# x, context and output laid out with one DRAM run for each partition, and the gate load moved behind the second quarter's stacking transfers

**Trace summary.** How to read it: one execution, slowest core, us unless ns; L and a number is a source line. 1 busy time by engine, 2 the same in 40 slices (tenths; PEclk the granted TensorE clock), 3 DMA queues, 4 the chain that set the end, 5 groups by cost and what they waited for, 6 DMA issues and landing times.

```text
span 182.8 us, 3998 instructions; the slowest of 8 cores (179.0 to 182.8 us)
## 1 busy us (share of the span) xinstructions
PE 165.5 (90%) x1375; PEld 134.8 (74%) x1375; DVE 132.9 (73%) x351; ACT 117.9 (64%) x302; POOL 100.0 (55%) x138
## 2 busy tenths in 40 slices
PE   7869668999999888989999999999898999999972
PEld 6758456767877666757789788878686888988861
DVE  0699745988887979898596478877879967465651
ACT  2666544976875566546587967676763567786780
POOL 4634512686099587614257466668624355575652
PEclk9999987999999999999999999999999999999999
DMA  5854944343723800000000000000000100000001
GB/s 134 184 146 112 225 146 110 86 113 72 277 55 75 283 4 4 2 4 2 4 2 0 0 0 4 2 0 4 0 0 2 57 0 4 0 0 2 4 0 59
DMA packets 10748, 9.95 MB, mean 54 GB/s; under 512 B 1808, under 2 KB 10320, under 8 KB 10320
## 3 DMA queue, kind: packets, MB, share of 16 engines
q1 hardware_dynamic: 9232, 8.68, 17.5%
q10 hardware_dynamic: 1496, 1.02, 2.0%
HBM read 5.99 MB, written 0.52 MB: 36 GB/s over the span
## 4 chain that ended last, share of the span: by engine, by line
PE 60%; DVE 14%; DMA 8%; ACT 7%; POOL 4%; issue 3%; SPq 1%; POOLq 1%; ACTq 1%; DVEq 0%
PE pY L1003 11%; PE pV L920 5%; DMA stacks<-split 4%; PE pS L877 4%; PE pT L906 4%; PE pV L1003 3%; PE pX L800 3%; PE pH L990 3%; PE pU L992 3%; PE pH L992 3%; PE pH L991 3%; PE pU L990 3%; PE pU L991 3%; DMA xl<-x_dram 2%; PE pT L905 2%
## 5 line engine op out<-in xcount | busy, mean ns | idle before, releaser
L481 POOL TENSOR_TENSOR xw<-qr,xw 128x512 f32<-128x512 f32 x18 | 23.3, 1292 | 17.1 <-ACT qr L592 9.2
L481 POOL TENSOR_TENSOR xw<-kr,xw 128x512 f32<-128x512 f32 x17 | 21.8, 1285 | 18.6 <-ACT kr L592 15.9
L1003 PE MATMUL pY<-w_d,xn1T 128*128 128x128 f32 x216 | 28.8, 276 | 0.8 <-ACT kr L594 0.8
L1003 PEld LDWEIGHTS pY<-w_d,xn1T 128*128 128x128 f32 x216 | 27.5, 191 | 2.8 <-issue 1.4
L676 DVE TENSOR_REDUCE mx<-pS 128x4 f32<-128x512 f32 x32 | 21.9, 685 | 9.9 <-PE pS L877 9.9
L780 DVE SCALAR_TENSOR_TENSOR th<-th,pH 128x512 f32<-128x512 f32 x27 | 18.4, 682 | 12.6 <-ACT th L576 12.2
L536 ACT ACTIVATE PT<-pT 128x512 f32<-128x512 f32 x32 | 19.1, 596 | 9.4 <-PE pT L906 9.2
L576 ACT ACTIVATE th<-pH 128x512 f32<-128x512 f32 x27 | 16.4, 608 | 10.4 <-PE pH L992 10.4
L592 ACT ACTIVATE qr<-pY,comb 128x128 f32<-128x128 f32 x64 | 18.3, 374 | 6.4 <-PE pY L1003 6.4
L786 DVE SCALAR_TENSOR_TENSOR xn1T<-th,pU 128x512 f32<-128x512 f32 x27 | 18.5, 687 | 2.6 <-PE pY L1003 1.7
L877 PE MATMUL pS<-stacks 120*128 120x128 bf16 x128 | 12.8, 223 | 4.4 <-DMA stacks<-split 3.1
(11 more groups left out here) (183 smaller groups left out, 416.8 us busy)
## 6 DMA issues: line engine op xcount, KB each, us to landing
stacks<-split SPq DMA_DIRECT2D x20, 128.0 KB
gate_raw<-gate_dram SPq DMA_DIRECT2D x1, 1152.0 KB, 9.6
up_raw<-up_dram SPq DMA_DIRECT2D x1, 1152.0 KB, 8.5
w_d<-down_dram SPq DMA_DIRECT2D x1, 1152.0 KB, 6.0
xl<-x_dram SPq DMA_DIRECT2D x4, 128.0 KB, 4.5
stacks<-split ACTq DMA_DIRECT2D x4, 128.0 KB
ctxs<-ctxT_dram SPq DMA_DIRECT2D x1, 480.0 KB, 8.8
stacks<-bias_rows_dram SPq DMA_DIRECT2D x3, 128.0 KB
```

The source lines that it names most:

```text
L481: pool.tensor_tensor(so_far, yw[i % 2], so_far, ALU.add).then_inc(s.acc_ok, 1)
L1003: last = pe.matmul(Y_BANK[SECOND[i]][:, q * SEQ:(q + 1) * SEQ], gb[:, i % 2, q * SEQ:(q + 1) * SEQ], w_d[:, e, :], start=True, stop=True)
```

**Old kernel.**

| what | value |
|---|---|
| time, median of 3 runs | 184.43 us (184.06 to 184.48) |
| the profiled execution's own time | 184.65 us |
| its span, slowest core (the cores: 179.0 to 182.8) | 182.8 us |
| PE busy, share of the span | 165.5 us, 90% |
| VectorE (DVE), ScalarE (ACT), GpSimd (POOL) busy | 132.9, 117.9, 100.0 us |
| first x load of the chain, issue to landing | 4.45 us, from 1.83 us |
| last stacking transfer of quarter 0: issue starts, then to landing | 16.55 us, 7.79 us |
| the gate load is issued | 17.39 us |
| quarter 1's last two stacking transfers (`ST.10`, `ST.11`) are issued | from 31.08 us |
| context, late columns, rows: issue to landing | 8.8, 8.9, 8.2 us |
| the last output transfers, to landing | 1.9 and 2.0 us |
| DMA packets under 512 B, and in all | 1,808 and 10,748 |

**Reference program.**

```python
x = x + attention(layernorm(x))            # causal, rotary q and k, ALiBi, 16 heads
x = x + cross_attention(layernorm(x), ctx) # keys = values = ctx, masked by length
t = layernorm(x)
combine = route(t)                         # 4 of 16 experts, by groups
h, u = einsum('td,edf->etf', t, gate_w), einsum('td,edf->etf', t, up_w)
y = einsum('etf,efd->etd', silu(h) * u, down_w)
x = x + einsum('etd,te->td', y, combine) + shared_experts(t)
```

**Patch.** In DRAM, x goes from (batch, position, width) to (quarter, position, batch in quarter, width), the context from one block of (width, keys) for each batch to (width, batch, keys), the output from (batch, position, width) to (position, batch, width). Every partition's data of one transfer are then contiguous in DRAM: 1,024 B in place of two runs of 512 B for a quarter of x, 3,840 B in place of eight runs of 480 B for the context, and 2,048 B or 1,024 B in place of runs of 512 B for the output. `LG.0` moves from behind `ST.5` to behind `ST.11`.

```diff
 SYNC_ORDER = steps("""
-    LX.0 LM.0 LX.1 LQ.0 LK.0 LB.0 LX.2 LX.3 LC.0 LL.0 LR.0 ST.1 ST.2 ST.4 ST.5 LG.0 ST.7 ST.8 LB.1 ST.10 ST.11 ST.12 ST.13 ...
+    LX.0 LM.0 LX.1 LQ.0 LK.0 LB.0 LX.2 LX.3 LC.0 LL.0 LR.0 ST.1 ST.2 ST.4 ST.5 ST.7 ST.8 LB.1 ST.10 ST.11 LG.0 ST.12 ST.13 ...
     LB.2 LU.0 ST.18 ST.19 ST.20 ST.21 ST.22 ST.23 LD.0 O.0
 """)
...
-    x_c = x.rearrange("(c b) s d -> c s b d", b=QB)
-    out_c = out.rearrange("(c b) s d -> c s b d", b=NB)
...
-                sp.dma_start(xl[:, quarter(i), :], x_c[i]).then_inc(s.x_in[i], 16)
+                sp.dma_start(xl[:, quarter(i), :], x[i]).then_inc(s.x_in[i], 16)
...
-                    sp.dma_start(ctxs[:, :, :], ctxT.rearrange("b d k -> d b k")).then_inc(s.c_in, 16)
+                    sp.dma_start(ctxs[:, :, :], ctxT).then_inc(s.c_in, 16)
...
-                    sp.dma_start(out_c[0], x2[:, 0:NB, :]).then_inc(s.out_ok, 16)
+                    sp.dma_start(out[:, 0:NB], x2[:, 0:NB, :]).then_inc(s.out_ok, 16)
...
-            sp.dma_start(out_c[1][:, 0:QB], x2[:, NB:NB + QB, :]).then_inc(s.out_ok, 16)
+            sp.dma_start(out[:, NB:NB + QB], x2[:, NB:NB + QB, :]).then_inc(s.out_ok, 16)
...
-            act.dma_start(out_c[1][:, QB:NB], x2[:, NB + QB:2 * NB, :]).then_inc(s.out_ok, 16)
+            act.dma_start(out[:, NB + QB:2 * NB], x2[:, NB + QB:2 * NB, :]).then_inc(s.out_ok, 16)
```

More of the change, by code:

```diff
@@ L115 @@
 SYNC_ORDER = steps("""
-    LX.0 LM.0 LX.1 LQ.0 LK.0 LB.0 LX.2 LX.3 LC.0 LL.0 LR.0 ST.1 ST.2 ST.4 ST.5 LG.0 ST.7 ST.8 LB.1 ST.10 ST.11 ST.12 ST.13 ST.14 ST.15 ST.16 ST.17
+    LX.0 LM.0 LX.1 LQ.0 LK.0 LB.0 LX.2 LX.3 LC.0 LL.0 LR.0 ST.1 ST.2 ST.4 ST.5 ST.7 ST.8 LB.1 ST.10 ST.11 LG.0 ST.12 ST.13 ST.14 ST.15 ST.16 ST.17
     LB.2 LU.0 ST.18 ST.19 ST.20 ST.21 ST.22 ST.23 LD.0 O.0
@@ L1082 @@
     }
-    split = {"x": a["x"], "ctxT": a["ctx_1024"].transpose(0, 2, 1), "lens": a["_lenS2"]}
+    split = {
+        "x": a["x"].reshape(CORES, QUARTERS, QB, SEQ, DM).transpose(0, 1, 3, 2, 4),
+        "ctxT": a["ctx_1024"].reshape(CORES, BATCH, KEYS, DM).transpose(0, 3, 1, 2), "lens": a["_lenS2"].reshape(CORES, BATCH),
+    }
     per_core = [
-        {f"{k}_dram": np.ascontiguousarray(v)
-         for k, v in ({k: v[core * BATCH:(core + 1) * BATCH] for k, v in split.items()} | whole).items()}
+        {f"{k}_dram": np.ascontiguousarray(v) for k, v in ({k: v[core] for k, v in split.items()} | whole).items()}
         for core in range(CORES)
@@ L1090 @@
     args = [nc.dram_tensor(k, v.shape, mybir.dt.from_np(v.dtype), kind="ExternalInput").ap() for k, v in per_core[0].items()]
-    args.append(nc.dram_tensor("out_dram", (BATCH, SEQ, DM), F32, kind="ExternalOutput").ap())
+    args.append(nc.dram_tensor("out_dram", (SEQ, BATCH, DM), F32, kind="ExternalOutput").ap())
     decoder(nc, *args)
     results = run_bass_kernel_spmd(nc, per_core, core_ids=list(range(CORES))).results
-    return np.concatenate([r["out_dram"] for r in results])
+    return np.concatenate([r["out_dram"].transpose(1, 0, 2) for r in results])
```

**Effect.** Change in run time: +1.9%.

| what | before | after |
|---|---|---|
| time, median | 184.45 us (184.06 to 184.53, 4 runs) | 187.78 us (187.63 to 188.26, 4 runs) |
| ratio, 95% interval | | 1.0194 (1.0177 to 1.0212) |
| span of the slowest core (the cores) | 182.8 us (179.0 to 182.8) | 185.7 us (181.3 to 185.7) |
| quarter 0's transfers: ScalarE's wait for the last, by core | 0.22 to 3.12 us | none |
| ScalarE's wait for the gate load, by core | none | 2.51 to 4.83 us |

The kernel became 1.9% slower. The first fence is ScalarE's timeline of the kernel after on its slowest core, core 2 (in the kernel before it was core 6; start, us, engine, line, instruction, and in brackets the idle time ahead of it and what ended it).

A forecast was written before the change was run, and what follows sets the result against it. Before 40 us the kernel was taken as bound by quarter 0's last stacking transfer. Gains and losses of 4.6 - 2.5 + 0.2 = 2.3 us, less 0.3 us for TensorE's idle time, gave 182.4 us, range 180.6 to 184.6 us.

The forecast's parts named there:

- Where the kernel is bound: Before 40 us: quarter 0's last stacking transfer, landing at 24.35 us with the gate load behind it, makes every engine wait.
- the gain from ending that wait: Quarter 0's units come 4.6 us earlier: about 3 us of wait and 1.6 us of slow-clock matmuls go.
- the new wait for the gate weights: At ScalarE's first rounding: ready at about 32.0 us, load landing at 34.5 us, a loss of 2.5 us.
- The prediction's own strongest rival: Gate load takes 9.6 us, lands at 37.4 us; TensorE's clock falls again; 186.0 us. Slower by over 0.3%: chance 0.16.
- The clock, 0.3 us: 0.3 us taken off the gain for TensorE's idle time during the new wait for the gate weights.
- The layouts, 0.2 us: Longer DRAM runs gain 0.2 us together on the path, at the first x load and the last output transfer.

**Why the prediction was wrong.**

**Where the kernel is bound: right.** The prediction said that the last stacking transfer of quarter 0 (the copies that lay out q and k for the scores of the first two batches), with the gate load issued right behind it, held up every engine before 25 us, and that taking the load away would end that wait. After the change no core waits there; with only the layouts changed and the load left in place, seven of eight cores still wait up to 1.6 us. In the other runs with the load moved, up to three cores wait there, for 0.4 us at most.

**The first step that failed: the gain from ending that wait, taken as 4.6 us.** It was read from the slowest core, where the wait was 3.12 us and TensorE's clock then fell to 0.54 and 0.60. On the other seven cores the same wait was 0.2 to 1.8 us, and their clock stayed full from 24 to 30 us. The exponential just ahead of the first rounding of the gate weights (`T.2`) came 1.3 us earlier on the median core after the change; on the core that had been the slowest, it came 3.4 us earlier (36.11 to 32.76 us). A gain that is the one unlucky core's does not move the time by that much: before the change a second core, with 1.5 us of that wait and a full clock behind it, ended at 182.0 us beside its 182.8. One core shows that this error was enough to turn the sign: on core 0 the load took 6.7 us and the new wait was 2.5 us, both as forecast, and still the exponential behind the rounding (`T.3`) came at 35.84 us, against 34.84 us before.

**The second step that failed: the new wait for the gate weights, taken as 2.5 us.** The prediction had the load go out at 27.8 us and land 6.7 us later, with ScalarE ready at 32.0 us. On the slowest core ScalarE was ready at 33.0 us, the load went out at 28.8 us, and it took 9.0 us, close to the 9.6 us of the kernel before rather than the 6.0 us of the down load. In medians it took 8.4 us in its old place and 8.6 us in the new one. The down load goes out with one stacking transfer just ahead of it and none behind; the gate load's new place has two ahead and quarter 2's behind it. The wait was 4.83 us on the slowest core and 4.4 us on the median one. Of the two durations at hand the forecast leaned to the wrong one. The prediction's own strongest rival named this course, with the load at 9.6 us, and put the time at 186.0 us, 1.8 us too low.

**The clock, 0.3 us, was mis-sized.** TensorE stood idle for 4.61 us behind ScalarE, and its granted clock was 0.50 to 0.54 from 38 to 44 us, which is the lower level, 1.2 GHz. With 36 idle-filling matmuls in that gap the clock stayed full, and the stretch of four exponentials behind the wait took 6.84 us in place of 7.72: 0.9 us is the clock's. On the median core the gain was thus 3.3 us short, the wait 1.9 us long and the clock 0.6 us dearer, together 5.8 us, about as far as `T.7`, the exponential four places behind `T.3`, came later than forecast; the kernel's time, 187.78 us in place of 182.4, shows 5.4 us of it. The Trainium skill, TensorE: Matmul & The Clock Gate, "Part 1: The HAM clock gate (the "warmup" mystery)", has two effective clocks, 1.2 GHz for an idle array and 2.4 GHz for a busy one; the rows at 0.50 and at 1.00 agree, and a stretch at 0.75 holds some of each.

**The layouts, 0.2 us: not contradicted, not shown.** Alone they gave a ratio of 0.9979 with an interval from 0.9947 to 1.0012. The context landed sooner, which nobody waited for. The first x load landed about 0.5 us sooner in the median, the second, which starts the path, 0.4 us later with the layouts alone and at about the same time in the whole change.

**The main cause.** The change is 1.9% slower, 3.3 us, because the move won only 1.3 us ahead of the gate weights on the median core and cost a new wait of 4.4 us for them. On the slowest core ScalarE must round the gate weights between two exponentials at about 33 us, and the load that now goes out at 28.8 us lands at 37.85 us: ScalarE stands for 4.8 us, TensorE runs out of work behind it and comes back at half clock. With the roundings moved to slots behind the landing, nobody waits for the load and the ratio falls from 1.0194 to 1.0044; with the idle time filled and the wait left, it falls only to 1.0124. The second part of the loss comes up when the first is taken away: the load also holds up the stacking transfers queued behind it. With the later roundings TensorE then waits 0.5 to 2.9 us for quarter 2's transfers (the last issued, its bias rows) on seven cores, and putting the load back to its old place takes the ratio to 0.9937. With the load two transfers earlier ScalarE hardly waits, but quarter 1's transfers come late by 1.6 to 3.2 us and the ratio is 1.0101. In the run with the load in its old place and the later roundings, the up load follows quarter 2's last transfer at once and no core waits at quarter 2: so it is the gate load's new place that makes those transfers late. Whether the up load behind adds to it is open: in a run in which it went out 0.8 to 2.7 us later, six cores still waited, for 1.2 to 3.8 us.

The Trainium skill, DMA: Bandwidth & Descriptors, "Queues, rings and completion order", says that each DMA engine consumes the descriptors of one issuing queue in ring order. By that rule a stacking transfer behind the gate load waits for its turn. The run with the load two transfers earlier agrees: on its slowest core the load landed at 34.06 us, and the matmul that waits for the two transfers issued behind it came at 37.58 us. With the later roundings the rule alone does not account for the wait: the gate load had landed 0.8 to 1.1 us before the bias rows were even issued, and what was late there was that issue, behind one of 2.2 to 2.9 us in place of 0.62 us, and then the landing, up to 9.2 us after it. In the kernel before, the load went out behind quarter 0's last transfer, and that one was late all the same: with the load moved away the wait is gone on all eight cores, with the layouts alone it is there on seven. How a load behind a transfer delays it is not settled by these runs.

**What to carry to other kernels.**

A large load in a queue of small urgent transfers has two prices: the wait of its own reader, and the delay of the transfers around it. Before moving it, set its landing (issue plus the time that it took under the traffic of its new place, not the shortest time on the page) against the instant at which its first reader comes, after the shift that the move itself brings. Read a wait on every core before pricing it: the profiled slowest core may be the only one that has it at full size.

**What the runs showed that was not expected.**

- A 1,152 KB load took 5.3 to 7.2 us from issue to landing where few transfers were around it (the down load), and 6.8 to 10.7 us among stacking transfers (gate and up loads; both over all cores of the three runs with the roundings moved to later slots).
- A large load made small transfers late even past its own landing. With the later roundings and the gate load in its new place, quarter 2's transfers had all landed 6.7 to 9.2 us after the issue of the last of them, its bias rows of 128 KB; with the load in its old place, 4.7 to 5.6 us. SyncE's issue just ahead of the bias rows took 1.1 to 2.9 us in place of 0.62 us.
- Much the same idle time of TensorE did and did not bring the lower clock. Idle for 2.87 us ahead of quarter 2's first score matmul, with the later roundings, its clock stayed full in the following stretches. Idle for 3.02 us ahead of quarter 1's, with the load two transfers earlier, it fell to near half behind it. The fences have stretches of 2 us of the two runs' slowest cores (busy time of PE, PEld, DVE, ACT and POOL with the number of instructions, granted clock, DMA share, GB/s), the later roundings first:

```profile
44.00:46.00 2.00, 0.00 (x0) 0.00 (x0) 0.00 (x0) 0.61 (x1) 1.58 (x1) 1.00 0.83 226
46.00:48.00 2.00, 1.36 (x23) 1.07 (x23) 0.89 (x2) 0.48 (x1) 0.00 (x0) 1.00 0.36 138
48.00:50.00 2.00, 1.96 (x37) 1.28 (x30) 1.78 (x7) 1.62 (x7) 1.19 (x3) 1.00 0.08 29
```

```profile
36.00:38.00 2.00, 0.42 (x5) 0.28 (x5) 0.00 (x0) 0.00 (x0) 1.93 (x2) 1.00 0.59 134
38.00:40.00 2.00, 2.00 (x29) 1.57 (x29) 1.48 (x3) 1.17 (x3) 0.67 (x1) 0.57 0.60 127
40.00:42.00 2.00, 2.00 (x19) 1.88 (x16) 1.15 (x3) 0.60 (x1) 0.00 (x0) 0.58 0.88 185
```

- Cutting the packets under 512 B from 1,808 to 784 and all packets from 10,748 to 8,700 moved the time by no amount that the runs can tell from zero (ratio 0.9979, 0.9947 to 1.0012, with the layouts alone).
